# Routed experts by sorted blocks: tokens scattered to expert regions, 23 blocks with register addresses

### What does this kernel compute?

```python
# x: 4 x 256 tokens of 256; before this: a Mamba-like cross attention, a 1.58-bit FFN, a 16-head cross attention
b, s, h = hidden_states.shape                 # hidden_states = layernorm(x)
x = hidden_states.reshape(-1, h)              # T = 1024 tokens
scores = softmax(x @ gate_weight.T)           # E = 8 experts
topk_w, topk_idx = top_k(scores, 2)
topk_w = topk_w / (sum(topk_w) + 1e-20)
cw = zeros((T, E)).at[arange(T)[:, None], topk_idx].add(topk_w)
g = silu(einsum('th,efh->tef', x, w_gate)) * einsum('th,efh->tef', x, w_up)   # F = 176
y = einsum('te,teh->th', cw, einsum('tef,ehf->teh', g, w_down))
y = y + swiglu(x, sw_gate, sw_up, sw_down)    # shared expert, FS = 352
out = x_res + tanh(g_ffn[1]) * y
```

### What was edited?

The shared expert is computed apart, token tile by token tile (8 tiles). For the routed ones each token's row is written twice to a table of slots in memory, once for each of its two experts: rank matmuls count how many earlier tokens chose the same expert, and an indirect DMA on GpSimd scatters the row (with its own number as a 257th word) to the expert's region. A small table of 23 entries gives each block of 128 rows its first slot and its expert; SyncE and TensorE read it into registers. Every block is loaded, transposed, split, multiplied with the weights of its expert (resident in SBUF, chosen by register), and its 128 results are scattered by token number into a second table in memory. At the end the two results of every token are loaded and added with their weights. All weights are split before the blocks, 22 chunks, high parts on ACT and low parts on POOL. The slot table is filled with row numbers of a dump area earlier in the program.

```diff
+BLOCKS = 2 * T // P + E - 1
+SLOTS = 8 * T + (BLOCKS - 2 * T // P) * P
+NXB = 6
+NYB = 3
+WCHUNKS = 22
...
+    for j in range(WCHUNKS):
+        yield END - 10 + 0.4 * j, "w_split", j
+    for b in range(B - 1):
+        yield END - 6.5 + 1.3 * b, "x_split", b
+    yield END + AT["x_split3"], "x_split", B - 1
+    for i in range(NT):
+        t = END + 0.72 * i + (0.1 if i >= NT - 2 else 0)
+        yield from at(t, i, "s_gu", "s_T", "s_down")
...
 (SyncE)
+            for c in range(8):
+                sp.dma_start(d["slots"][T * c:T * c + T, :], d["fill"][T * c:T * c + T, :]).then_inc(s["ld_fill"], 16)
...
+            sp.wait_ge(s["blocks_ready"], 2)
+            sp.wait_ge(s["scattered"], 16 * 2 * NT)
+            for k in range(BLOCKS):
+                row = sp.value_load(blocks[0:1, 8 + k:9 + k], min_val=0, max_val=SLOTS - P)
+                if k >= NXB:
+                    sp.wait_ge(s["b_xT"], k - NXB + 1)
+                    sp.wait_ge(s[f"stored{(k - NXB) % NYB}"], 16 * ((k - NXB) // NYB + 1))
+                sp.dma_start(xb[k % NXB], d["slots"][bass.ds(row, P), :]).then_inc(s[f"ld_xb{k % NXB}"], 16)
+            for j in range(NYB):
+                sp.wait_ge(s[f"stored{j}"], 16 * len(range(j, BLOCKS, NYB)))
+            for b in range(B):
+                sp.dma_start(both[:, 2 * b:2 * b + 2], d["by_slot"][2 * S * b:2 * S * b + 2 * S, :].rearrange("(i p s) c -> p i s c", i=2, s=2)
+                             ).then_inc(s[f"ld_both{b // 2}"], 16)
...
 (TensorE)
+            def b_xT(k):
+                pe.wait_ge(s[f"ld_xb{k % NXB}"], 16 * (k // NXB + 1))
...
+            def b_gu(k):
+                e = expert[k]
+                pe.wait_ge(s["b_xL"], k + 1)
+                if k >= 2:
+                    pe.wait_ge(s["mul_done"], NT + k - 1)
+                three(pe, ps[:, k % 2, 0:2 * F],
+                      [(bxH[k % 2][:, c * P:c * P + P], bxL[k % 2][:, c * P:c * P + P], GUH[:, c, bass.ds(e, 1), :], GUL[:, c, bass.ds(e, 1), :])
+                       for c in range(2)]).then_inc(s["b_gu"], 1)
...
+            def b_down(k):
+                e = expert[k]
+                pe.wait_ge(s["hid_lo"], NT + k + 1)
...
+                three(pe, ps[:, 6 + k % 2, 0:DM],
+                      [(bhH[k % 2][:, c * P:c * P + P], bhL[k % 2][:, c * P:c * P + P], DH[c][:, bass.ds(e, 1), :], DL[c][:, bass.ds(e, 1), :])
+                       for c in range(2)]).then_inc(s["down_done"], 1)
...
+            pe.wait_ge(s["blocks_ready"], 2)
+            words = [pe.value_load(blocks[0:1, j:j + 1], min_val=0, max_val=2 ** 24 - 1) for j in range(3)]
+            for k in range(-2, BLOCKS + 1):
+                if k + 2 < BLOCKS:
+                    b_xT(k + 2)
+                if 0 <= k + 1 < BLOCKS:
+                    expert[k + 1] = pe.snap((words[(k + 1) // 8] >> (3 * ((k + 1) % 8))) & 7)
+                    b_gu(k + 1)
+                if 0 <= k < BLOCKS:
+                    b_hT(k)
+                if 0 <= k - 1:
+                    b_down(k - 1)
...
 (ScalarE)
+            def b_y(k):
+                act.wait_ge(s["down_done"], NT + k + 1)
+                if k >= NYB:
+                    act.wait_ge(s[f"stored{k % NYB}"], 16 * (k // NYB))
+                act.copy(yb[k % NYB], ps[:, 6 + k % 2, 0:DM]).then_inc(s["down_evac"], 1)
...
 (VectorE, at the end)
+                    for slot in range(2):
+                        link(dve.scalar_tensor_tensor(x[:, i, :], both[:, i, slot, :], tcw[:, i, slot:slot + 1], x[:, i, :],
+                                                      ALU.mult, ALU.add))
...
 (GpSimd)
+            def m_scatter(b):
+                if b == 0:
+                    pool.wait_ge(s["ld_fill"], 144)
+                pool.wait_ge(s["xms_copy"], 2 * b + 2)
+                pool.wait_ge(s["place_done"], b + 1)
+                for j in range(2):
+                    for slot in range(2):
+                        pool.indirect_dma_start(d["slots"][:, :], bass.IndirectOffsetOnAxis(ap=place[:, 2 * b + j, slot:slot + 1], axis=0),
+                                                xms[:, j, slot, :], None).then_inc(s["scattered"], 16)
...
+            def w_split(j):
+                high, raw, low = chunk_of_weights(j)
+                pool.wait_ge(s["wsplit"], j + 1)
+                pool.tensor_tensor(low, raw, high.bitcast(F32), ALU.subtract).then_inc(s["wsplitL"], 1)
+
+            def store(k):
+                pool.wait_ge(s["down_evac"], NT + k + 1)
+                pool.wait_ge(s[f"ld_xb{k % NXB}"], 16 * (k // NXB + 1))
+                pool.indirect_dma_start(d["by_slot"][:, :], bass.IndirectOffsetOnAxis(ap=xb_id[k % NXB], axis=0), yb[k % NYB], None
+                                        ).then_inc(s[f"stored{k % NYB}"], 16)
```

More of the change, by code:

```diff
@@ L64 @@
 RING = 3
-FIRST = 3
-ORDER = [(ft, c) for c in range(2) for ft in range(FIRST)] + [(ft, c) for ft in range(FIRST, FT) for c in range(2)]
 AT = {
@@ L173, in plan @@
             yield 16 * (b - 1) + AT[name + "1" if b == 1 and name != "a_lnT" else name], name, b
+    routing = ("m_stat", "m_xn", "m_T", "m_route", "m_pick", "m_mask", "m_rank", "m_pos", "m_scatter", "m_weight")
     for b in range(B - 1):
-        yield from at(16 * b + 15, b, "m_stat", "m_xn", "m_T", "m_route", "m_pick", "m_weight", "m_spread", "m_cwT")
-    for name in ("m_stat", "m_xn", "m_T", "m_route", "m_pick", "m_weight", "m_spread", "m_cwT"):
+        yield from at(16 * b + 15, b, *routing)
@@ L177, in plan @@
+    for name in routing:
         yield END + AT[name + "3"], name, B - 1
[L178 to L186, removed]
+    yield END + AT["m_blocks3"], "m_blocks", 0
@@ L268, in build, with shared_space @@
         iota8 = sb("iota8", [P, E])
-        cwR = sb("cwR", [P, 2, E], F32R)
-        rti = sb("rti", [P, NT, E], U32)
+        e1024 = sb("e1024", [P, E])
+        before = sb("before", [P, P])
+        slot_id = sb("slot_id", [P, NT, 2], U32)
+        place = sb("place", [P, NT, 2], U32)
+        tcw = sb("tcw", [P, NT, 2])
+        kconst = sb("kconst", [1, 3, 24])
+        kf = sb("kf", [1, 6, 24])
+        blocks = sb("blocks", [1, 32], U32)
+        rti = sb("rti", [P, NT, E], U32)
+        def shared_space(*tensors):
+            with ExitStack() as extent:
+                return [extent.enter_context(nc.sbuf_tensor(name, shape, dt)) for name, shape, dt in tensors]
+        bcz, u, w12q, work, stage, xT, ctxH, ctxL, sel = shared_space(
+            ("bcz", [P, 4096], F32), ("u", [P, 2, T], F32), ("w12q", [P, 2, 2048], BF16), ("work", [P, 9216], F32), ("stage", [P, 6144], F32),
+            ("xT", [P, 2, 2, 2, S], F32R), ("ctxH", [P, B, PAD + S], F32R), ("ctxL", [P, B, PAD + S], F32R), ("sel", [P, 8, P], F32R))
+        eraw, _, sraw = shared_space(("eraw", [P, 8192], F32), ("gap", [P, 15360], F32), ("sraw", [P, 5152], F32))
+        elow, workr, stager, slow = shared_space(("elow", [P, 8192], F32R), ("workr", [P, 9216], F32R), ("stager", [P, 6144], F32R),
+                                                 ("slow", [P, 5152], F32R))
         cwb = cstage[:, 0:TAPS * DI].rearrange("p (j e) -> p j e", j=TAPS)
@@ L335, in build @@
[L335 to L341, removed]
+        xmH = stager[:, 2048:4096].rearrange("p (k t) -> p k t", k=2)
@@ new lines, in build, with chunk_of_weights @@
+        shDH, shDL = [a.rearrange("p (c o) -> p c o", c=3) for a in (rA[:, 7040:7808], slow[:, 3456:4224])]
+        def chunk_of_weights(j):
+            if j < 2:
+                high, c0, n, rows = rA[:, 5632 + 704 * j:6336 + 704 * j], 2048 + 704 * j, 704, P
+            elif j == 2:
+                high, c0, n, rows = rA[:, 7040:7808], 3456, 768, P
+            elif j < 14:
+                high, c0, n, rows = rA[:, 512 * (j - 3):512 * (j - 2)], 512 * (j - 3), 512, P
+            else:
+                high, rows, n = rK[0:F2, 512 * (j - 14):512 * (j - 13)], F2, 512
+                c0 = 5632 + 512 * (j - 14) if j < 18 else 512 * (j - 18)
+            raw, low = (eraw, elow) if 3 <= j < 18 else (sraw, slow)
+            return high, raw[0:rows, c0:c0 + n], low[0:rows, c0:c0 + n]
@@ new lines, in build @@
+        sg = [work[:, 512 * i:512 * i + FS] for i in range(2)]
+        hm = [work[:, 1024 + 512 * i:1024 + 512 * i + FS] for i in range(2)]
+        yb = [work[:, 2048 + 256 * i:2304 + 256 * i] for i in range(NYB)]
+        shH = [workr[:, 3072 + 768 * i:3456 + 768 * i] for i in range(2)]
+        shL = [workr[:, 3456 + 768 * i:3840 + 768 * i] for i in range(2)]
+        xb = [work[:, 5120 + ROW * i:5120 + ROW * i + ROW] for i in range(NXB)]
+        xb_id = [work[:, 5120 + ROW * i + DM:5120 + ROW * i + ROW].bitcast(U32) for i in range(NXB)]
@@ new lines, in build @@
+        bxH, bxL = [[stager[:, 512 * i + c:512 * i + c + 256] for i in range(2)] for c in (0, 256)]
+        bhH, bhL = [[stager[0:F2, 1024 + 512 * i + c:1024 + 512 * i + c + 256] for i in range(2)] for c in (0, 256)]
+        both = stage[:, 2048:6144].rearrange("p (i s c) -> p i s c", i=NT, s=2)
```

(140 more changed lines are left out.)

377 lines of the change are left out of this document (212 added, 165 removed).

### What did one profiled run look like?

One profiled execution on the slowest core, in us unless ns is written; L12 is line 12 of the kernel. 1 busy time (PEld: TensorE's weight loads), 2 busy tenths in 40 slices (PEclk: granted clock), 3 DMA queues, 4 the chain that ended last, 5 costly groups with the idle time before them and its releaser, 6 DMA issues.

```text
span 693.0 us, 9440 instructions
## 1 busy us (share of the span) xinstructions
PE 607.2 (88%) x2900; PEld 455.2 (66%) x2900; DVE 498.6 (72%) x1040; ACT 368.9 (53%) x769; POOL 407.1 (59%) x388
## 2 busy tenths in 40 slices
PE   4788779675886789989999899999999889999996
PEld 3443335433444568867878678788888667787785
DVE  4688989879995677868998689966876574444323
ACT  2987975584442763478434774455445453333331
POOL 1087878594675866867677776687865222222222
PEclk9999999998998899999999999999999999999999
DMA  8500011000010000000000000200000201110001
GB/s 315 237 2 0 0 61 62 0 0 0 1 31 1 1 1 1 1 0 1 1 1 2 0 1 1 91 2 0 2 1 0 68 24 46 46 45 24 1 0 61
DMA packets 8208, 19.68 MB, mean 28 GB/s; under 512 B 1432, under 2 KB 4888, under 8 KB 7264
## 3 DMA queue, kind: packets, MB, share of 16 engines
q1 hardware_dynamic: 8080, 18.73, 7.8%
q0 software_dynamic: 80, 0.36, 0.2%
HBM read 18.04 MB, written 1.05 MB: 28 GB/s over the span
## 4 chain that ended last, share of the span: by engine, by line
PE 44%; DVE 17%; issue 5%; ACT 2%; POOL 2%; POOLq 0%; DVEq 0%; ACTq 0%
PE ps L410 16%; PE ps L628 6%; PE ps L745 6%; PE ps L653 5%; PE ps L664 5%; DVE hs L1315 3%; PE ps L640 2%; DVE rr L1287 2%; PE ps L616 2%; PE ps L731 1%; ACT work L947 1%; DVE stage L1309 1%; DVE stage L1307 1%; DVE work L1331 1%; DVE rr L1290 1%
## 5 line engine op out<-in xcount | busy, mean ns | idle before, releaser
L947 ACT ACTIVATE work<-ps,hs,rq 128x256 f32<-128x256 f32 x128 | 71.1, 560 | 113.6 <-DVE hs L1320 111.3
L1482 POOL TENSOR_TENSOR work<-work,bcz 128x512 f32<-128x512 f32 x64 | 82.0, 1290 | 22.2 <-DVE work L1146 22.1
L1560 POOL TENSOR_TENSOR rK<-work,rK 128x512 fp32r<-128x512 f32 (+1 forms) x28 | 36.1, 1289 | 96.2 <-ACT rK L995 96.2
L483 PE MATMUL ps<-work,nwin 128*128 128x512 f32 x128 | 71.1, 639 | 12.8 <-DVE stage L1152 7.1
L410 PE MATMUL ps<-rA 128*128 128x512 f32 (+1 forms) x304 | 78.9, 393 | 1.1 <-DVE x L1336 1.1
L1549 POOL TENSOR_TENSOR work<-work,hs 128x512 f32<-128x512 f32 x64 | 66.8, 1044 | 17.0 <-DVE hs L1325 17.0
L1529 POOL TENSOR_TENSOR work<-work 128x512 f32<-128x512 f32 x60 | 62.5, 1043 | 22.6 <-ACT work L940 22.2
L1315 DVE TENSOR_REDUCE hs<-ps 128x2 f32<-128x512 f32 x64 | 44.0, 687 | 40.4 <-PE ps L628 40.0
L664 PE MATMUL ps<-G,work 128*128 128x256 f32 x256 | 68.1, 389 | 4.4 <-DVE work L1331 4.0
L628 PE MATMUL ps<-stage 128*128 128x256 f32 x256 | 66.6, 383 | 0.4 <-DVE work L1146 0.4
L653 PE MATMUL ps<-work,ctxn 128*128 128x256 f32 x256 | 66.9, 384 | 0.0
(11 more groups left out here) (236 smaller groups left out, 1398.7 us busy)
## 6 DMA issues: line engine op xcount, KB each, us to landing
bcz<-in_moe SPq DMA_DIRECT2D x14, 384.0 KB, 3.0
stage<-in_w SPq DMA_DIRECT2D x2, 1024.0 KB, 8.9
G<-in_Wo SPq DMA_DIRECT2D x1, 2048.0 KB, 13.5
x<-in_x SPq DMA_DIRECT2D x1, 1024.0 KB, 7.9
cstage<-in_Wk SPq DMA_DIRECT2D x1, 1024.0 KB, 4.7
work<-in_WvT SPq DMA_DIRECT2D x1, 1024.0 KB, 6.7
stage<-in_Wq SPq DMA_DIRECT2D x1, 1024.0 KB, 5.1
cstage<-in_Wq SPq DMA_DIRECT2D x1, 1024.0 KB, 5.2
```

Source lines behind the costliest of these rows:

```text
L483: pe.matmul(ps[:, Y_BANK, :], nwin[:, P - CH - CH * jj:2 * P - CH - CH * jj], hC[n % HC], start=(jj == 0), stop=(jj == JT - 1)).then_inc(s ...
L947: act.activation(Pb[n % 4][:, qt, :], ps[:, n % 2, qt * S:qt * S + S], ACT.Exp, bias=hs[:, n % 4, 2 + qt:3 + qt], scale=rq[:, (n // GRP) % ...
L1482: pool.tensor_tensor(hC[n % HC], hb[n % HB], Cs[hf], ALU.mult).then_inc(s["hc_done"], 1)
```

### What were the times without the change?

| | |
|---|---|
| time, median of 3 runs | 698.97 us (694.89 to 699.54) |
| the profiled execution | 695.13 us, span 693.0 us |
| PE / DVE / ACT / POOL busy over the span | 607.2 / 498.6 / 368.9 / 407.1 us |
| granted TensorE clock, mean | 0.969 |
| last attention heads, 520 to 540 us: PE / POOL busy | 20.0 / 9.6 us of 20 |
| experts, 580 to 680 us: PE busy in each 20 us | 20.0 |
| last 13 us, 680 to 693: PE busy | 7.4 us |

### Faster or slower?

The edit cost 2.7% of the run time.

| | before | after |
|---|---|---|
| time, median | 698.3 us | 716.3 us |
| ratio, 95% interval | | 1.027 [1.023, 1.031] |
| last normalisation of the attention (POOL) | 542.7 us | 576.1 us |
| first matmul of the expert stage | 552.7 us | 587.4 us |
| from there to the end of the span | 140.3 us | 126.4 us |

What follows compares the result with a forecast made beforehand. The last stage was taken as TensorE-bound, its 134 us of PE work becoming 87. 553 + 10 (attention delay) + 30 (shared expert) + 4 + 69 (blocks) + 19 (tail) = 685, plus 2 to time: 687; predicted 686 us, 664 to 710.

Steps and rivals of the forecast that it cites:

- the term for the attention's delay: End of the attention: 22 weight-split subtractions, 30 us on POOL, plus the scatters delay it by 10 us.
- The shared expert: Start of the new expert stage: eight tiles of 3.7 us, about 30 us; block table and first loads add 4.
- A block: Routed part of the expert stage: 3.0 us a block instead of 2.5, 69 us for 23 blocks.
- the reload of a row buffer behind a store: In the blocks: a load waits for the store six blocks earlier, a loop close to 7 us.
- PE's work in a block: Matmuls and transposes of one routed block: 2.5 us on PE, 57 us for 23 blocks.
- the store's 1.2 and 2 us: In the blocks' reload loop: software scatter 1.2 us, landing 2 us.
- The register-addressed matmuls: In each block: some cost of the expert's register address on 12 matmuls, included in the 3.0 us.
- The tail: After the last block: store, 2 MB gather, sixteen weighted adds and output, about 19 us against 6 before.
- Their sum: Expert stage: shared expert 30, block table and first loads 4, blocks 69, tail 19 us.
- The strongest way to slower: In the blocks: register addressing and the reload loop hold a block at 4.2 us, 97 us of blocks, time 715.

### Why was the prediction wrong?

The prediction said 686 us, 664 to 710, probably faster; 716.3 us were measured, 2.7% slower.

**The main cause.** The preparation of the new expert stage is woven into the attention before it, and the attention had no room for it. The expert stage begins 34.6 us later (587.4 instead of 552.7 us) and is only 13.9 us shorter (126.4 instead of 140.3 us). With the weight splits moved behind the attention, and the ranks and scatters of the first three of four batches left out, the attention's last normalisation was where it had been (542.1 us, before 542.7) and the kernel took 679.5 us, 2.7% faster than before (ratio 0.973 [0.968, 0.977]).

**The step that failed** was the term for the attention's delay: "I put the delay of the attention's end, with the scatters before it, at 10 us". It measured 33.5 us at the last normalisation. Taken out one after the other, it consists of three parts (each with those before it already out, so another order could share them out otherwise; each figure compares one profiled execution with one):

- The splits of the weights, with the load that the first of them waits for: 12.6 us (with them behind the attention the last normalisation moved from 576.1 to 563.5), and 14.0 us of time (716.3 to 702.3). The prediction saw that POOL's subtractions stand ahead of the last normalisations. It did not count that ACT, in order as well, waits 6.8 us in front of the last softmaxes for weights whose place in SBUF comes free only when the attention's projections end: their loads are issued at 537.2 and 537.6 us and ACT goes on at 547.5.
- The scatters of three batches: 5.4 us (left out, 563.5 to 558.1), of which the median time shows nothing (702.3 to 702.0, single executions from 697.1 to 708.1). They occupy POOL for 15 us; spread singly in the program's order, or put later where POOL had more idle time, they cost no less than together.
- The rank work: 16.0 us (left out as well, 558.1 to 542.1), and 22.5 us of time (702.0 to 679.5). Between the two profiled executions the difference is 19.5 us, of which about 3 lie in the blocks and not in the attention. This term was missing from the sum. It is a few operations per batch, on data of 8 or 16 elements per partition. What the trace of the changed kernel shows of its way, in the third batch: two additions of 16 and 8 elements take about 1 us each while POOL works, the copy out of PSUM that PE needs stands behind them, PE waits 2.76 us, and four matmuls then take 1.84 instead of 1.03 us; the stretch from 520 to 540 us has a granted clock of 0.83 and 80 matmuls, where the kernel before, in its stretch with the same batch's routing (500 to 520 us), has 1.00 and 107. In the first two batches PE waits 1.9 and 1.6 us at the same copy; without the rank work never above 0.5 us. How the 16 us divide into DVE's operations, POOL's copies, the rank matmuls and the clock was not measured apart.

Not all of the 16 us is new. The kernel before spreads routing weights in the same places, which the new one does not: 13 small DVE operations for the third batch (509.2 to 515.0 us), but in two groups with the copy that PE needs between them, and PE waits at most 0.5 us there. So the number of small operations alone does not explain the wait. Counted from the first normalisation to the last, the run without ranks gained 4.4 us on the kernel before (3.8 us behind, then 0.6 ahead), and the run with ranks but without scatters lost 14.3 (1.1, then 15.4): an estimate, from these, of what the rank work delays the attention beyond the spreading that it replaces is 14 us.

**What was right.** The other terms were each near their size. The shared expert was put at 30 us with 4 for the block table and first loads, and took 38.8 to the first block. A block was put at 3.0 us and took 2.93, with PE waiting for the reload of a row buffer behind a store, as forecast. That it came so near is in part luck: PE's work in a block was put at 2.5 us, and two undisturbed blocks took 2.12 each at the full clock; the waits for the reload (7.1 us in all) and a mean clock of 0.91, with 0.72 behind the two longest of these waits, took back 0.8 us a block instead of the 0.5 that was forecast. The prediction had no row for the store's 1.2 and 2 us; they measured 0.96 on POOL and 2.4 to land. The register-addressed matmuls showed no visible price: those of 352 columns follow each other at 0.16 us in a block and in the shared expert, which has none. The tail was put at 19 us and took 20.3. Their sum, 122 us, compares with 126.4 measured. The strongest way to slower that was named, blocks of 4.2 us, did not happen.

**A first test that misled.** Moving the splits behind the attention first changed nothing (715.8 us): the last normalisation came 9.5 us earlier, the shared stage took 15.5 us longer. One addition of two elements on DVE stood 12 us behind POOL's unbroken row of subtractions. With that addition moved out of the way the same kernel took 702.3 us.

### What carries over to other kernels?

A stage that is made cheaper by preparing it earlier is paid for in the stage that hosts the preparation. Idle time of the engine that gets the work is no measure of that price: scatters moved to where POOL had idle time gained nothing. Ask at each place in the program what stands behind the new work on its in-order engine, and who waits for that: small operations count by this, not by their length. When work is moved off a path and the time stays, look for the wait that moved with it before dropping the theory.

### What did the runs show of the hardware?

A VectorE operation with both inputs in SBUF can be held through a whole row of GpSimd instructions: an addition of 2 elements per partition took 12.06, 11.52 and 12.67 us in three kernels that had the split subtractions beside it, and 0.15 us without them. In one of them GpSimd ran twelve subtractions of 1.25 us from 598.2 to 613.1 us, the addition began at 601.0 and ended at 613.1. VectorE's operations with one input in PSUM took their usual 0.53 us beside the same subtractions, in the kernel with the addition moved away. Elsewhere the hold was about one instruction: an addition of 16 elements took 1.06 us in the attention, beside a GpSimd multiplication (L1747, 521.95 to 522.99 us), and 0.17 us where GpSimd was idle, in the same kernel (the same line of the program, third and last batch):

```profile
521.96 1.06 DVE L1539 TENSOR_TENSOR inT<-inT 128x16 f32<-128x16 f32 x1
...
600.31 0.17 DVE L1539 TENSOR_TENSOR inT<-inT 128x16 f32<-128x16 f32 x1
```

```profile
521.95 1.04 POOL L1747 TENSOR_TENSOR work<-work,rv 128x512 f32<-128x512 f32 x1
522.95 1.04 POOL L1732 TENSOR_TENSOR work<-work 128x512 f32<-128x512 f32 x1
```

The addition ended at 523.02 us although GpSimd's next instruction had begun at 522.95 without a gap. So a missing gap is not enough for the long hold; what makes the difference was not tested.

The Trainium skill, page "SBUF — State Buffer", section "Who interferes with whom", says that a VectorE instruction with two SBUF inputs contends with a GpSimd instruction that reads SBUF; its section "Summary: rules for kernel authors" adds that the second one to issue blocks until the first finishes. The traces agree that it blocks, and that operations with one input in PSUM were not held (0.53 us); in the length the three long holds differ, since they lasted through about ten GpSimd instructions and not one.

An indirect scatter of 128 rows occupied GpSimd for 0.96 to 1.2 us and landed, in the median, 2.4 us (1 KB rows to the result table) or 3.3 us (257-word rows) after its issue.
